# Cross-attention of a perceiver block: the next pair of heads projected within the attention steps of the present pair, keys as high and low arrays, scores as 64-row products

## The chip, the cores and the metric

The kernel runs on the eight NeuronCores of one Trainium2 chip. Two cores share one batch element: each has all 4096 context tokens and all 256 latents of that element in its keys and values, computes the cross-attention of all 256 latents, and takes 128 of them through the last layers. The metric is the device time of the slowest core in microseconds. Before the change it is 675.61 us, the median of 3 runs (674.78 to 675.74).

## The reference

```python
x = x + _L0_xattn_ref(ctx_1024, _layernorm(x), ...)   # 256 latents attend to 4096 context + 256 latent tokens
x = x + _L0_attn_ref(_layernorm(x), ...)              # self-attention, circulant projections
x = x + _L0_ffn_ref(_layernorm(x), ...)               # 16 experts, 4 chosen, and one shared
# inside _L0_xattn_ref: heads, dim_head = 16, 64
q = lat @ Wq
kv = concatenate([x, lat], axis=1) @ Wkv
dots = einsum('bhid,bhjd->bhij', q, k) * scale
attn = softmax(dots, axis=-1)
out = einsum('bhij,bhjd->bhid', attn, v)
return out @ Wout
```

Everything is float32 outside. Inside the kernel a float32 operand of a product is split in a high and a low 16-bit part, and a product is the sum of three terms: high by high, high by low, low by high.

## The kernel before, in words

The change touches the cross-attention alone (function `cross_attention`). It works on two heads at a time, so there are 8 pairs of heads (`PAIRS`), and on 256 keys at a time, so a pair has 17 steps (`NS`): 4352 tokens.

For each pair the kernel goes through two loops, one behind the other.

The projection loop (`project_step`) computes in each step the keys of 256 tokens (`key_step`: 6 products of 256 columns into `psK`), trial scores of the step before (`guess_step`: 4 products, line 678, of the high parts of 64 rows each, two heads on two halves of the array's rows), and the values of four steps back (`value_step`: 12 products of 128 columns into `psV`). ScalarE brings keys and values from PSUM to SBUF (lines 389, 390, 409, 410), VectorE takes the maximum of the trial scores over the keys (line 543) and forms one head's low part of the keys (line 525), GpSimd forms the other head's low part (line 292) and that of the values (line 307). The array `KS` holds, for each head, 64 rows of high and 64 rows of low parts, so that one product of 128 rows sums two of the three terms. The third term needs high keys against low queries. It takes the high keys from `KU`, a copy that the DMA queue of SyncE makes, and row 64 of it is a constant, against which the shift of the softmax (minus the maximum) is written as row 64 of `QB`. That is the product of 65 rows.

Between the loops the maxima are reduced to one number per query and head (lines 564, 567), turned to a row by a small product (line 755), and copied to `QB` (lines 428, 570).

The attention loop (`attend_step`) computes in each step scores (line 696: 4 products of 128 rows and 4 of 65 rows, 256 columns each), the exponentials on ScalarE (line 419), the low part of the exponentials on VectorE (640 columns, line 551) and GpSimd (384 columns, line 316), and adds to the sums over values: 8 products of the high part (`high_step`, line 707, 129 columns) and 8 of the low part (`low_step`, line 719, 65 columns). After the last step VectorE reads the sums, divides and stores them (lines 577 to 584).

All order is written by hand: each engine has its own list of instructions, and they meet at semaphores. TensorE, ScalarE, VectorE and GpSimd each work strictly in the order of their list.

## Time and profile before

| | before |
|---|---|
| median of 3 runs | 675.61 us |
| lowest and highest run | 674.78, 675.74 us |
| profiled execution: span of the slowest core (7) | 674.2 us |
| spans of all cores | 669.8 to 674.2 us |
| TensorE products, busy | 576.3 us, 85% |
| TensorE weight loads, busy | 454.3 us, 67% |
| VectorE busy | 488.2 us, 72% |
| ScalarE busy | 471.5 us, 70% |
| GpSimd busy | 468.6 us, 70% |
| first query product of cross-attention to the last exponential | 61.5 to 553.6 us |

The span is the time from the first to the last instruction of the profiled core, and the page gives no other time for that execution. The run times are 0.6 to 1.5 us above the span. Busy time of TensorE counts each product from its issue to the end of its drain, so neighbouring products overlap in it. What one product really takes from the engine is the distance between the starts of two neighbours. In a timeline a row with "x4" is four instructions merged: the start is that of the first, the length runs to the end of the last.

### The profile page before, as it was taken

Reading aid. Unit: us, or ns where it says so; the run is one execution under the profiler, and the core shown is the slowest. Engines: PE = TensorE matmul, PEld = TensorE weight load, DVE = VectorE, ACT = ScalarE, POOL = GpSimd, SP = SyncE. Lnnn points to the kernel's source line nnn. Section 1 sums busy time; section 2 is a strip of 40 time slices with the busy share of each in tenths; the row PEclk is TensorE's granted clock in tenths of the full one; section 3 lists DMA queues with packets and bytes.
Section 4 is the critical chain, followed back from the end, with each engine's and each line's share of the span. In section 5 each row is a group of like instructions: output and inputs, shape, how many; then the busy total and the mean of one; then the engine's idle time right before and its main releaser. Section 6 shows DMA issues by size and latency. Waiting matters only on the chain. (4 is left out here: it accounts for less than half of the span.)

```text
span 674.2 us, 17635 instructions; the slowest of 8 cores (669.8 to 674.2 us)
## 1 busy us (share of the span) xinstructions
PE 576.3 (85%) x6906; PEld 454.3 (67%) x6906; DVE 488.2 (72%) x746; ACT 471.5 (70%) x1003; POOL 468.6 (70%) x488
## 2 busy tenths in 40 slices
PE   0045999999999999999999999999999997695887
PEld 0034678777967886797789679877967885463454
DVE  3699885697589659767965995697589652665985
ACT  3475786697679668866976886787679673364773
POOL 6627569777967886696779678767967881341695
PEclk9996899999999999999999999999999997655899
DMA  7941910011001001100100020011001000970000
GB/s 195 324 73 54 255 43 2 6 40 26 3 20 34 17 3 35 33 2 19 36 18 2 20 49 2 6 32 34 2 21 33 18 2 1 278 237 1 0 1 8
DMA packets 25874, 33.54 MB, mean 50 GB/s; under 512 B 3904, under 2 KB 20672, under 8 KB 25024
## 3 DMA queue, kind: packets, MB, share of 16 engines
q1 hardware_dynamic: 25792, 32.41, 18.0%
q8 instruction: 55, 0.90, 0.6%
q14 instruction: 27, 0.22, 0.1%
HBM read 23.36 MB, written 0.13 MB: 35 GB/s over the span
## 5 line engine op out<-in xcount | busy, mean ns | idle before, releaser
L316 POOL TENSOR_TENSOR PL<-PR 128x384 f16<-128x384 f32 x136 | 196.5, 1451 | 12.5 <-ACT PR L419 2.0
L551 DVE TENSOR_TENSOR PL<-PR 128x640 f16<-128x640 f32 x136 | 120.9, 893 | 101.3 <-ACT PR L419 101.3
L419 ACT ACTIVATE PR<-psS 128x1024 f32<-128x1024 f32 x136 | 139.6, 1026 | 64.4 <-PE psS L696 55.9
L543 DVE TENSOR_REDUCE maxes<-psS 128x4 f32<-128x1024 f32 x136 | 165.8, 1224 | 4.0
L292 POOL TENSOR_TENSOR KS<-Kf,KS 64x256 f16<-64x256 f32 x136 | 91.5, 673 | 62.2 <-ACT Kf L390 62.1
L307 POOL TENSOR_TENSOR VP<-Vf,VP 128x256 f16<-128x256 f32 x136 | 89.0, 654 | 37.9 <-ACT VP L410 24.0
L389 ACT ACTIVATE KS<-psK 64x256 f16<-64x256 f32 x224 | 84.8, 379 | 10.7 <-PE psK L609 9.4
L707 PE MATMUL psK<-VP,PR 128*128 128x129 f16 x1088 | 84.6, 220 | 1.7 <-ACT PR L419 1.7
L696 PE MATMUL psS<-QA,KS 128*128 128x256 f16 x544 | 81.9, 273 | 2.2 <-DVE KS L525 2.2
L696 PE MATMUL psS<-QB,KU 65*128 65x256 f16 x544 | 80.6, 272 | 0.0
L707 PEld LDWEIGHTS psK<-VP,PR 128*128 128x128 bf16 x1088 | 71.2, 98 | 7.9 <-POOL VP L307 2.9
L609 PE MATMUL psV<-Wqkv_hi,XT_hi 128*128 128x128 f16 x544 | 76.1, 221 | 0.0
L609 PE MATMUL psV<-Wqkv_hi,XT_lo 128*128 128x128 f16 x544 | 74.8, 219 | 0.0
L609 PE MATMUL psV<-Wqkv_lo,XT_hi 128*128 128x128 f16 x544 | 74.8, 219 | 0.0
L409 ACT ACTIVATE Vf<-psV 128x256 f32<-128x256 f32 x136 | 52.5, 386 | 26.0 <-PE psV L609 20.1
L678 PE MATMUL psS<-KS,QA 64*128 64x256 f16 x544 | 54.0, 277 | 14.7 <-DVE maxes L543 9.4
L696 PEld LDWEIGHTS psS<-QB,KU 65*128 65x128 f16 x544 | 52.5, 97 | 6.6
L719 PE MATMUL psK<-VP,PL 128*128 128x65 f16 x1088 | 55.5, 194 | 1.4 <-POOL PL L316 1.2
L609 PEld LDWEIGHTS psV<-Wqkv_hi,XT_hi 128*128 128x128 f16 x544 | 37.7, 98 | 24.9 <-ACT VP L410 18.5
L410 ACT ACTIVATE VP<-psV 128x256 f16<-128x256 f32 x136 | 52.4, 385 | 0.0
L525 DVE SCALAR_TENSOR_TENSOR KS<-psK,KS 64x256 f16<-64x256 f32 x112 | 46.8, 418 | 4.8 <-ACT Kf L390 0.3
L696 PEld LDWEIGHTS psS<-QA,KS 128*128 128x128 f16 x544 | 44.0, 98 | 7.8 <-DVE KS L525 3.5
(258 smaller groups left out, 1055.4 us busy)
## 6 DMA issues: line engine op xcount, KB each, us to landing
W_late<-in_experts SPq DMA_DIRECT2D x11, 768.0 KB, 12.2
KU<-KS SPq DMA_DIRECT2D x64, 128.0 KB, 2.3
W_early<-in_experts SPq DMA_DIRECT2D x6, 768.0 KB, 13.4
W_early<-in_ctx SPq DMA_DIRECT2D x4, 1024.0 KB, 20.5
KS<-in_L_xattn_Wkv SPq DMA_DIRECT2D x1, 2048.0 KB, 14.6
OT<-in_L_xattn_Wq SPq DMA_DIRECT2D x1, 1024.0 KB, 8.0
Wout<-in_L_xattn_Wout SPq DMA_DIRECT2D x1, 1024.0 KB, 27.1
KU<-KS SPq DMA_DIRECT2D x16, 32.0 KB, 1.9
```

Of the source, the lines that this page charges most:

```text
L292: nc.gpsimd.tensor_tensor(KS[0:64, 1, cols], Kf[64:128, s % 2, :], KS[64:128, 1, cols], ALU.subtract).then_inc(k_lo2, 1)
L307: nc.gpsimd.tensor_tensor(vflat[:, tiles, XDH + 1:VW], Vf[:, buf, :].rearrange("p (t d) -> p t d", d=XDH), vflat[:, tiles, 0:XDH], ALU.sub ...
L316: nc.gpsimd.tensor_tensor(PL[:, buf, CUT:], PR[:, buf, CUT:], hi, ALU.subtract).then_inc(rest_pool, 1)
L389: nc.scalar.activation(KS[rows, h, s * SLOT:(s + 1) * SLOT], k[rows, :], ACT.Copy, scale=KV_DOWN)
L419: nc.scalar.activation(PR[:, buf, :], psS[:, buf, :], ACT.Exp, scale=S_SCALE).then_inc(probs, 1)
L543: nc.vector.tensor_reduce(maxes[:, ds(s, 1), :], psS[:, buf, :].rearrange("p (u n) -> p u n", u=4), AX.X, ALU.max).then_inc(guess_read, 1)
L551: nc.vector.tensor_tensor(PL[:, buf, 0:CUT], PR[:, buf, 0:CUT], hi, ALU.subtract).then_inc(rest_dve, 1)
L609: last = nc.tensor.matmul(out, w, m, start=(i == 0), stop=(i == len(pairs) - 1))
L678: last = nc.tensor.matmul(psS[:, buf, u * SLOT:(u + 1) * SLOT], QA[rows, h, i * P:(i + 1) * P], KS[rows, h, ds(s * SLOT, SLOT)], start=Tru ...
L696: last = nc.tensor.matmul(out, k, q, start=(part == 0 and t == 0), stop=(part == 1), skip_group_check=True)
L707: nc.tensor.matmul(acc[:, h, i, 0:VW], hi[:, 2 * a + 1:2 * (a + P):2], vflat[:, ds(s * 4 + t * 2 + h, 1), :], start=s < 1 and t == 0 and i ...
L719: last = nc.tensor.matmul(acc[:, h, i, 0:XDH + 1], PL[:, buf, a:a + P], vflat[:, ds(s * 4 + t * 2 + h, 1), 0:XDH + 1], start=False, stop=F ...
```

## The change

The two loops become one. There are nine stages of 17 steps (`STAGES`). In stage j the pair j is projected, and the pair j-1 is attended to. Stage 0 only projects, stage 8 only attends. In a step of stages 1 to 7, TensorE does the trial scores of the step before, the scores of the attended pair, the keys, both sums over values of the step before, and the values of two steps back. The first step of a stage carries in addition the end of the maximum, the row of shifts and the query product.

Keys are now kept as an array of high parts and an array of low parts (`KT`), 128 rows each with one head on rows 0 to 63 and the other on rows 64 to 127. One ScalarE copy makes the high parts and one VectorE instruction the low parts. The DMA copies, the array `KU` and GpSimd's part in the keys are gone. A score step is 12 products of 64 rows and 256 columns (three terms, two key tiles, two heads) and 2 products of 64 rows and 512 columns for the shift. Since three PSUM regions are now in use at once, keys, values, trial scores and scores have one buffer each in stages 1 to 7 (two each in stage 0, and two for scores in stage 8).

The diff, cut to its core:

```diff
-LATE_STEPS = [0]
-EARLY_V = NS - len(LATE_STEPS)
-LATE_V = {s: EARLY_V + i for i, s in enumerate(LATE_STEPS)}
+STAGES = PAIRS + 1
+V_LAG = 2
...
-        KS = sb("KS", [P, 2, NTOK], F16)
-        KU = sb("KU", [P, 2, NTOK], F16)
+        KT = sb("KT", [P, 2, NTOK], F16)
...
-        Kf = sb("Kf", [P, 2, SLOT], F32)
...
-        QA = sb("QA", [P, 2, NLAT], F16)
-        QB = sb("QB", [P, 2, NLAT], F16)
+        QT = sb("QT", [P, 2, 2, NLAT], F16)
+        QR = sb("QR", [P, NLAT], F16)
+        ones = sb("ones", [P, P], F16)
...
+        acc = psA[:, :, :].rearrange("p h (i v) -> p h i v", i=2)
+
+        def k_psum(n):
+
+            return psA[:, 0, 0:SLOT] if n < NS and n % 2 == 1 else psK[:, 0:SLOT]
+
+        def v_psum(n):
+            return psA[:, 1, 0:SLOT] if n < NS and n % 2 == 1 else psV[:, 0:SLOT]
+
+        def guess_buf(n):
+
+            return (n + 1) % 2 if n < NS else 1
+
+        def score_buf(m):
+
+            return (m + NS) % 2 if m >= (PAIRS - 1) * NS else 0
+
+        psT = [psS[:, g, :].rearrange("p (c n) -> p c n", c=DC) for g in range(2)]
         psO = psS[:, :, :].rearrange("p a (b n) -> p (a b) n", b=2)
 
         w_in = [sem(f"w_in{i}") for i in range(2)]
...
-                    for h in range(2):
-                        sp.dma_start(KU[0:64, h, cols], KS[64 * h:64 * h + 64, h, cols]).then_inc(k_copied, 16)
 
         @block.gpsimd
         def _(pool):
...
-            def key_step(at, s):
-                act.wait_ge(k_proj, at + s + 1)
-
-                act.wait_ge(k_lo2, AHEAD + (at if s < 2 else at + s - 1))
-                k = k_psum(s)
-                for h in range(2):
-                    rows = slice(64 * h, 64 * h + 64)
-                    nc.scalar.activation(KS[rows, h, s * SLOT:(s + 1) * SLOT], k[rows, :], ACT.Copy, scale=KV_DOWN)
-                nc.scalar.activation(Kf[64:128, s % 2, :], k[64:128, :], ACT.Copy, scale=KV_DOWN).then_inc(k_hi, 1)
...
+            def key_step(n):
+                act.wait_ge(k_proj, n + 1)
+                s = n % NS
+                nc.scalar.activation(KT[:, 0, s * SLOT:(s + 1) * SLOT], k_psum(n), ACT.Copy,
+                                     scale=KV_DOWN).then_inc(k_hi, 1)
...
+                        n = j * NS + s
+                        if s == 0 and j == 0:
+                            query_step(0)
+                        if s == 0 and j > 0:
+                            value_step(n - 2)
+                            act.wait_ge(row_sum, j)
+                            nc.scalar.copy(QR[:, :], psK[:, 0:NLAT]).then_inc(row_ready, 1)
+                            value_step(n - 1)
+                            if j < PAIRS:
+                                query_step(j)
+                        if j > 0:
+                            prob_step(n - NS)
+                        if j < PAIRS:
+                            key_step(n)
+                            if s >= V_LAG:
+                                value_step(n - V_LAG)
...
+                        n = j * NS + s
+                        if s == 0 and j == 0:
+                            query_step(0)
+                        if n > 0 and n <= PAIRS * NS:
+                            max_step(n - 1)
+                        if s == 0 and j > 0:
+                            top_step(j - 1)
+                            if j >= 2:
+                                heads_step(j - 2)
+                            if j < PAIRS:
+                                query_step(j)
+                        if j > 0:
+                            prob_step(n - NS)
+                        if j < PAIRS:
+                            key_step(n)
+                heads_step(PAIRS - 1)
...
+                def key_step(n):
+                    p, s = divmod(n, NS)
+                    if n < NS and s % 2 == 0 and s < NS - 1:
+                        wait_split(pe, s // 2 + 1, DC - 1)
+                    if n < NS:
+                        if n >= 2:
+                            pe.wait_ge(k_lo, n - 1)
+                    else:
+                        pe.wait_ge(k_lo, n)
+                        if s == 0:
+                            pe.wait_ge(row_ready, p)
+                    project(k_psum(n), p * P + INNER, slice(s * SLOT, (s + 1) * SLOT)).then_inc(k_proj, 1)
...
+                def guess_step(n):
+                    p, s = divmod(n, NS)
+                    if s == 0:
+                        pe.wait_ge(q_lo, p + 1)
+                    if n >= NS:
+                        pe.wait_ge(guess_read, n)
+                    elif n >= 2:
+                        pe.wait_ge(guess_read, n - 1)
+                    pe.wait_ge(k_hi, n + 1)
+                    for i in range(IH):
+                        for h in range(2):
+                            u = h * IH + i
+                            rows = slice(64 * h, 64 * h + 64)
+                            last = nc.tensor.matmul(psS[:, guess_buf(n), u * SLOT:(u + 1) * SLOT],
+                                                    QT[rows, p % 2, 0, i * P:(i + 1) * P],
+                                                    KT[rows, 0, ds(s * SLOT, SLOT)], start=True, stop=True)
+                    last.then_inc(guess, 1)
...
+                    p, s = divmod(m, NS)
+                    if m == (PAIRS - 1) * NS + 1:
+                        pe.wait_ge(guess_read, PAIRS * NS)
+                    elif m > (PAIRS - 1) * NS + 1:
+                        pe.wait_ge(probs, m - 1)
+                    elif m > 0:
+                        pe.wait_ge(probs, m)
+                    else:
+                        pe.wait_ge(guess_read, NS - 1)
+                    pe.wait_ge(k_lo, m + 1)
+                    for k, q in TERMS:
+                        for t in range(2):
+                            for h in range(2):
+                                rows = slice(64 * h, 64 * h + 64)
+                                nc.tensor.matmul(psS[:, score_buf(m), h * 512 + t * NLAT:h * 512 + (t + 1) * NLAT],
+                                                 KT[rows, k, ds(s * SLOT + t * P, P)], QT[rows, p % 2, q, :],
+                                                 start=(k == 0 and q == 0 and t == 0), stop=False, skip_group_check=True)
+
+                def score_shift(m):
+
+                    for h in range(2):
+                        rows = slice(64 * h, 64 * h + 64)
+                        last = nc.tensor.matmul(psS[:, score_buf(m), h * 512:(h + 1) * 512], ones[rows, :],
+                                                QR[rows, :].unsqueeze(1).broadcast_to([64, 2, NLAT]),
+                                                start=False, stop=True, skip_group_check=True)
+                    last.then_inc(scores, 1)
+
+                def shift_rows(p):
+                    pe.wait_ge(top_ready, p + 1)
+                    for i in range(IH):
+                        last = nc.tensor.matmul(psK[:, i * P:(i + 1) * P], tops[:, i, :], turner[:, :], start=True, stop=True)
+                    last.then_inc(row_sum, 1)
...
+                query_step(0)
+                for s in range(NS):
+                    if s > 0:
+                        guess_step(s - 1)
+                    key_step(s)
+                    if s >= V_LAG:
+                        value_step(s - V_LAG)
+                for j in range(1, STAGES):
+                    for s in range(NS):
+                        n = j * NS + s
+                        m = n - NS
+                        if s == 0:
+                            guess_step(n - 1)
+                            value_step(n - 2)
+                            score_main(m)
+                            if j > 1:
+                                pv_high(m - 1)
+                                pv_low(m - 1)
+                            shift_rows(j - 1)
+                            value_step(n - 1)
+                            if j < PAIRS:
+                                query_step(j)
+                            pe.wait_ge(row_ready, j)
+                            score_shift(m)
+                            if j < PAIRS:
+                                key_step(n)
+                            continue
+                        if j < PAIRS:
+                            guess_step(n - 1)
+                            score_main(m)
+                            score_shift(m)
+                            key_step(n)
+                            pv_high(m - 1)
+                            pv_low(m - 1)
+                            if s >= V_LAG:
+                                value_step(n - V_LAG)
...
+                            score_main(m)
+                            score_shift(m)
+                            pv_high(m - 1)
+                            if s >= 2:
+                                pv_low(m - 2)
+                pv_low(PAIRS * NS - 2)
+                pv_high(PAIRS * NS - 1)
+                pv_low(PAIRS * NS - 1)
```

TensorE before, a projection step of pair 0 (L609 are the key and value products, L678 the trial scores):

```order
L678 MATMUL psS<-KS,QA 128x256 x4
L609 MATMUL psV<-Wqkv_hi,XT_hi 128x128 x2
L609 MATMUL psV<-Wqkv_hi,XT_lo 128x128 x2
L609 MATMUL psV<-Wqkv_lo,XT_hi 128x128 x2
L609 MATMUL psV<-Wqkv_hi,XT_hi 128x128 x2
L609 MATMUL psV<-Wqkv_hi,XT_lo 128x128 x2
L609 MATMUL psV<-Wqkv_lo,XT_hi 128x128 x2
L609 MATMUL psK<-XT_hi,Wqkv_hi 128x256 x2
L609 MATMUL psK<-XT_lo,Wqkv_hi 128x256 x2
L609 MATMUL psK<-XT_hi,Wqkv_lo 128x256 x2
L678 MATMUL psS<-KS,QA 128x256 x4
```

That step has its 64-row products between 128-row products on either side. And before, an attention step (L696 scores, L707 and L719 the sums over values):

```order
L696 MATMUL psS<-QA,KS 128x256 x4
L696 MATMUL psS<-QB,KU 128x256 x4
L707 MATMUL psK<-VP,PR 128x129 x8
L719 MATMUL psK<-VP,PL 128x65 x8
L696 MATMUL psS<-QA,KS 128x256 x4
```

That step has no 64-row product.

Now, a step of stage 1 (L642 trial scores, L663 scores, L671 the shift, L573 keys and values, L693 and L706 the sums over values):

```order
L642 MATMUL psS<-KT,QT 128x256 x4
L663 MATMUL psS<-QT,KT 128x256 x12
L671 MATMUL psS<-QR,ones 128x512 x2
L573 MATMUL psK<-XT_hi,Wqkv_hi 128x256 x2
L573 MATMUL psK<-XT_lo,Wqkv_hi 128x256 x2
L573 MATMUL psK<-XT_hi,Wqkv_lo 128x256 x2
L693 MATMUL psA<-VP,PR 128x129 x8
L706 MATMUL psA<-VP,PL 128x65 x8
L573 MATMUL psV<-Wqkv_hi,XT_hi 128x128 x2
L573 MATMUL psV<-Wqkv_hi,XT_lo 128x128 x2
L573 MATMUL psV<-Wqkv_lo,XT_hi 128x128 x2
```

The two kinds of step stand in one list (the row after the last one here is again a value product). All 64-row products of a step (L642, L663, L671) stand together, between 128-row products.

TensorE at the change of pairs, before (queries and first keys of the next pair into psS, then the last sums of the old pair):

```order
L609 MATMUL psS<-XT_hi,Wqkv_hi 128x256 x2
L609 MATMUL psS<-XT_lo,Wqkv_hi 128x256 x2
L609 MATMUL psS<-XT_hi,Wqkv_lo 128x256 x2
L609 MATMUL psS<-XT_hi,Wqkv_hi 128x256 x2
L609 MATMUL psS<-XT_lo,Wqkv_hi 128x256 x2
L609 MATMUL psS<-XT_hi,Wqkv_lo 128x256 x2
L719 MATMUL psK<-VP,PL 128x65 x8
L707 MATMUL psK<-VP,PR 128x129 x8
L719 MATMUL psK<-VP,PL 128x65 x8
```

And now (the last values of pair 1, the queries, the shift of the first scores, the first keys of pair 2, then its first trial scores):

```order
L573 MATMUL psV<-Wqkv_lo,XT_hi 128x128 x2
L573 MATMUL psV<-Wqkv_hi,XT_hi 128x128 x2
L573 MATMUL psV<-Wqkv_hi,XT_lo 128x128 x2
L573 MATMUL psV<-Wqkv_lo,XT_hi 128x128 x2
L573 MATMUL psS<-XT_hi,Wqkv_hi 128x256 x2
L573 MATMUL psS<-XT_lo,Wqkv_hi 128x256 x2
L573 MATMUL psS<-XT_hi,Wqkv_lo 128x256 x2
L671 MATMUL psS<-QR,ones 128x512 x2
L573 MATMUL psK<-XT_hi,Wqkv_hi 128x256 x2
L573 MATMUL psK<-XT_lo,Wqkv_hi 128x256 x2
L573 MATMUL psK<-XT_hi,Wqkv_lo 128x256 x2
L642 MATMUL psS<-KT,QT 128x256 x4
```

The shift product L671 of the first step has moved behind the queries, and the trial scores L642 of the new pair follow its first keys directly.

ScalarE at the same place, before (L419 exponential, L395 query copies, L389 and L390 key copies):

```order
L419 ACTIVATE PR<-psS 128x1024
L409 ACTIVATE Vf<-psV 128x256
L410 ACTIVATE VP<-psV 128x4x64
L419 ACTIVATE PR<-psS 128x1024 x16
L395 ACTIVATE QA<-psS 64x256 x2
L389 ACTIVATE KS<-psS 64x256 x2
L390 ACTIVATE Kf<-psS 64x256
L389 ACTIVATE KS<-psV 64x256 x2
L390 ACTIVATE Kf<-psV 64x256
L389 ACTIVATE KS<-psV 64x256 x2
```

And now (L371 and L373 value copies, L391 the shift row, L359 the query copy, L380 exponential, L364 key copy):

```order
L371 ACTIVATE VP<-psV 128x4x64
L373 ACTIVATE Vf<-psV 128x256
L371 ACTIVATE VP<-psV 128x4x64
L373 ACTIVATE Vf<-psV 128x256
L391 CAST QR<-psK 128x256
L371 ACTIVATE VP<-psV 128x4x64
L373 ACTIVATE Vf<-psV 128x256
L359 ACTIVATE QT<-psS 128x256
L380 ACTIVATE PR<-psS 128x1024
L364 ACTIVATE KT<-psK 128x256
L380 ACTIVATE PR<-psS 128x1024
L364 ACTIVATE KT<-psK 128x256
```

The key copy of the new pair now stands behind an exponential of the old one.

## Rows read from the trace of the kernel before

**Rows 1.** The page: span, busy time, granted clock in 40 slices.
```profile
span 674.2 us, 17635 instructions; the slowest of 8 cores (669.8 to 674.2 us)
...
PE 576.3 (85%) x6906; PEld 454.3 (67%) x6906; DVE 488.2 (72%) x746; ACT 471.5 (70%) x1003; POOL 468.6 (70%) x488
...
PEclk9996899999999999999999999999999997655899
```

**Rows 2.** Windows of pair 2, its projection and its attention: busy time, clock.
```profile
188.00:218.00 30.00, 28.50 (x351) 20.43 (x348) 28.41 (x40) 26.26 (x78) 20.19 (x30) 1.00 0.13 30
...
218.00:248.00 30.00, 29.42 (x427) 26.59 (x428) 17.48 (x22) 19.84 (x27) 25.92 (x22) 1.00 0.05 11
```

**Rows 3.** Line views: query copies from 120 us on, exponentials.
```profile
L395 ACT ACTIVATE QA<-psS x14: 377/380/382, 127.6 to 493.4; 64x256 f16<-64x256 f32 x14
...
L419 ACT ACTIVATE PR<-psS x136: 1025/1025/1033, 101.0 to 552.6; 128x1024 f32<-128x1024 f32 x136
```

**Rows 4.** Timeline, one projection step on TensorE: start us, us.
```profile
201.00 0.39 PE L678 MATMUL psS<-KS,QA 64*128 64x256 f16 x4
...
201.32 0.28 PE L609 MATMUL psV<-Wqkv_hi,XT_hi 128*128 128x128 f16 x2
...
202.00 0.38 PE L609 MATMUL psK<-XT_hi,Wqkv_hi 128*128 128x256 f16 x2
...
202.44 0.38 PE L609 MATMUL psK<-XT_hi,Wqkv_lo 128*128 128x256 f16 x2
...
202.76 0.39 PE L678 MATMUL psS<-KS,QA 64*128 64x256 f16 x4
```

**Rows 5.** Timeline, one attention step on TensorE.
```profile
229.60 0.60 PE L696 MATMUL psS<-QA,KS 128*128 128x256 f16 x4
...
230.48 0.62 PE L707 MATMUL psK<-VP,PR 128*128 128x129 f16 x8
...
231.18 0.60 PE L696 MATMUL psS<-QA,KS 128*128 128x256 f16 x4
```

**Rows 6.** Timeline, TensorE in the self-attention.
```profile
591.37 0.42 PE L1111 MATMUL a_psS<-aK_hi,QM_lo 32*128 32x256 f16 x1
591.39 0.42 PE L1111 MATMUL a_psS<-aK_lo,QM_hi 32*128 32x256 f16 x1
591.59 0.42 PE L1111 MATMUL a_psS<-aK_hi,QM_hi 32*128 32x256 f16 x1
```

**Rows 7.** Groups of the page: busy us, mean ns, idle before.
```profile
L543 DVE TENSOR_REDUCE maxes<-psS 128x4 f32<-128x1024 f32 x136 | 165.8, 1224 | 4.0
...
L551 DVE TENSOR_TENSOR PL<-PR 128x640 f16<-128x640 f32 x136 | 120.9, 893 | 101.3 <-ACT PR L419 101.3
...
L419 ACT ACTIVATE PR<-psS 128x1024 f32<-128x1024 f32 x136 | 139.6, 1026 | 64.4 <-PE psS L696 55.9
...
L409 ACT ACTIVATE Vf<-psV 128x256 f32<-128x256 f32 x136 | 52.5, 386 | 26.0 <-PE psV L609 20.1
...
L525 DVE SCALAR_TENSOR_TENSOR KS<-psK,KS 64x256 f16<-64x256 f32 x112 | 46.8, 418 | 4.8 <-ACT Kf L390 0.3
...
L316 POOL TENSOR_TENSOR PL<-PR 128x384 f16<-128x384 f32 x136 | 196.5, 1451 | 12.5 <-ACT PR L419 2.0
...
L307 POOL TENSOR_TENSOR VP<-Vf,VP 128x256 f16<-128x256 f32 x136 | 89.0, 654 | 37.9 <-ACT VP L410 24.0
```

**Rows 8.** Timeline of VectorE at the change of loops.
```profile
286.60 1.26 DVE L551 TENSOR_TENSOR PL<-PR 128x640 f16<-128x640 f32 x1 [0.72 <-ACT PR L419]
```

**Rows 9.** Timelines, last trial scores and first exponential of pair 2.
```profile
218.10 0.39 PE L678 MATMUL psS<-KS,QA 64*128 64x256 f16 x4
...
223.08 1.03 ACT L419 ACTIVATE PR<-psS 128x1024 f32<-128x1024 f32 x1
```

**Rows 10.** Timeline of the start of the first pair.
```profile
61.44 1.66 ACT L376 ACTIVATE PR<-psV,gbs 128x512 f32<-128x512 f32 x2 [1.37 <-POOL XT_lo L286]
...
68.09 0.61 PE L678 MATMUL psS<-KS,QA 64*128 64x256 f16 x4 [3.64 <-DVE QA L533]
```

More of the change, by code:

```diff
@@ L220, in cross_attention @@
         CUT = 5 * P
-        AHEAD = 1
-        COPIES = [(0, 1), *((s, 4) for s in range(1, NS, 4))]
-        K_COPIED = 16 * 2 * len(COPIES)
         QUARTER = NTC // 4
@@ L456, in _ @@
         def _(dve):
-            nc.vector.memset(spare[:, 2:3], 0.0).then_inc(sums_read, AHEAD)
             dve.wait_ge(gb_in, 64)
```

421 lines of the change are left out of this document (139 added, 282 removed).

## The prediction

> **What bounds the kernel now.** I read the page first, then the windows, then the line views, and last the timelines, where the price of a product can be seen. On the page TensorE is busy for 576 us of 674, and no other engine for more than 488; in the slices of the cross-attention its clock stands at 9, the top [rows 1]. In the windows of one pair, TensorE has hardly any idle time in either loop, and the granted clock is 1.00, that is 2.4 GHz [rows 2]. The fourteen query copies of pairs 1 to 7, two per pair and 0.4 us apart, start between 127.6 and 493.4 us, so a pair takes (493.4 - 0.4 - 127.6) / 6 = 60.9 us; the exponentials run from 101.0 to 552.6 us [rows 3]. Eight such periods are 487 of the 674 us, and only these change.
>
> Where do 60.9 us go? A projection step begins with trial scores at 201.00 and the next at 202.76: 1.76 us. In it the values take 0.68 (201.32 to 202.00), and the keys with what follows 0.76 (202.00 to 202.76) [rows 4]. The third pair of key products starts 0.44 behind the first, so six products are 0.66, or 0.11 each, and 0.10 us passes before the trial scores. The trial scores are four products of 64 rows and the merged row is 0.39 long. One drain is about 0.27, so the second two start 0.12 behind the first two: two heads on two halves of the rows run side by side, and four products cost 0.23, not 0.44. The values start 0.32 behind, so 0.09 is lost there too. I call these two losses switches between 128-row and 64-row products, 0.095 each; the step is full with them and nothing in it is a wait for another engine. An attention step is 229.60 to 231.18, 1.58 us: 0.88 for eight score products, and 0.70 for sixteen sums over values [rows 5]. Its 65-row products follow the 128-row ones without loss. So TensorE's own work for a pair is 17 x (1.76 + 1.58) = 56.8, the queries 0.66 and four row products 0.22: 57.7 us. The other 3.2 us are waits around the changes of loops.
>
> **The change part by part.** *Scores.* Removed are eight products at 0.11 = 0.88. Added are twelve of 64 rows, which make six pairs if the heads run side by side as in the trial scores, 6 x 0.11 = 0.66, and two of 512 columns side by side, 2 x 0.11 = 0.22: again 0.88. The number of terms times columns is the same. Bounds: the trial scores show only two pairs in a row, and the second comes 0.12 behind the first [rows 4]; with 0.12 for each pair a step would be 0.06 dearer. The longest series of partial rows is in the self-attention: two groups of 32 rows, starts 0.02 apart, each group going on every 0.22 us at the low clock, which is 256 columns at 1.2 GHz [rows 6]. Weight loads do not show there. I take 0.88.
>
> *Switches.* In stages 1 to 7 trial scores, scores and shift stand together, so a step has two switches, as a projection step has now. The first step of a stage alternates more: trial scores, values, scores, sums, row, values, queries, shift, keys make three blocks of 64 rows, four switches more, 0.38 us. In stage 8 each attention step gets two switches that it does not have today: 1.58 + 0.19 = 1.77 us.
>
> *TensorE's list.* A combined step is 1.76 + 1.58 = 3.34. A stage is 17 x 3.34 = 56.8, queries 0.66, two row products instead of four 0.11, four more switches 0.38: 57.9 us, 0.2 more than now. So all that can be gained per pair is of the 3.2 us of waits.
>
> *The other engines in a combined step.* VectorE: maximum 1.22, subtraction 0.89, low keys 0.42: 2.5 us. ScalarE: exponential 1.03, three copies at 0.39: 2.2. GpSimd: subtraction 1.45 and values 0.65: 2.1 [rows 7]. All are below 3.34. The two key copies that ScalarE loses in a step, GpSimd's work on keys and the DMA copies are off the path, hidden behind TensorE's list; they are worth nothing by themselves. With single buffers the question is the chain. Set the start of the trial scores to 0. The scores run 0.23 to 0.89, the shift to 1.11, and with its drain the exponential can start at about 1.3 and ends at 2.35. The key products run 1.2 to 1.87, and their copy, behind the exponential in ScalarE's list, ends at 2.76. The next trial scores need it at 3.34: 0.5 us to spare. The next scores need the exponential at 3.57: 1.2 to spare. VectorE's subtraction ends at 3.3, the low keys at 3.7, and the next key products need them at 4.55: 0.8 to spare. Were the subtraction slowed to 1.26, as once at the change of loops [rows 8], this would still be 0.4. The low sums need GpSimd at 5.2 and have it at 3.9. So I expect no wait in the steps themselves, and that the cover holds is the first thing to be tested.
>
> *The first step of a stage.* Trial scores 0, values 0.33, scores 1.1, sums 1.87, end 2.57. The maximum ends at 1.65, the two small reductions that follow it (0.3 and 0.2, my estimate from one 256-column instruction at 0.42 [rows 7]) at 2.2, so the row product does not wait. Values to 3.35, queries to 4.0, shift 4.1 to 4.3, keys to 5.07, next trial scores possible at 5.16. ScalarE meanwhile copies values (3.55 to 4.3) and queries (to 4.7), then stands the exponential of the old pair (4.75 to 5.8), and only then the key copy (to 6.2). The trial scores of the new pair need it: a wait of 1.1 us, and 0.1 more in the step behind. Bounds: zero, if copies are overlapped better than I count, and 3.2, today's waits, if the divisions of the old pair's sums (four short VectorE instructions) come in between as well. I take 1.2, the worked chain. A stage then takes 57.9 + 1.2 = 59.1 us against 60.9: 1.8 us less, seven times 12.6. Stage 1 has no sums at its start, 0.3 more.
>
> *The ends.* Stage 8: now the first exponential comes 5.0 us behind the last trial scores [rows 9]; after the change the shift needs no wait for a second buffer and comes at about 4.3. Its sixteen further steps at 1.77 and not 1.56 (101.0 to 126.2 in pair 0 alike) cost 3.3, less about 0.9 that TensorE makes up behind the first exponential: 1.7 more in all. Stage 0: the queries now wait for the last turned tile, at 61.44 + 1.66 = 63.10 us, 1.6 us later than today's start, while today's first trial scores wait until 68.09 for VectorE anyway [rows 10]. Fewer keys are projected in that wait, and values go along two steps earlier, while the clock is still low: I take 1.6 later, between 0 and 3. What lies behind the last exponential moves as a whole.
>
> Sum on the profiled execution: 674.2 - 12.6 - 0.3 + 1.7 + 1.6 = 664.6 us of span. The runs' median is 1.4 above the span, so the forecast is **666 us**. Its own range is 661 to 671: pairs at 0.12 would cost 136 x 0.06 = 8 us, but I hold half of that for the most, since the 0.12 is also what a single product shows behind a wait.
>
> **The rivals.**
>
> *A. The cover does not hold (slower).* In stages 1 to 7 ScalarE's chain from the shift over the exponential and the key copy must close before the next trial scores. If starts behind semaphores, or several waits ahead of one product, take 0.25 us more per step than I count, in 112 steps, that is 28 us against 12.6: about 684. It decides from 0.08 us per step. For it: five semaphores are now in each step, and every buffer is single. Against it: the attention steps of today carry four such waits at no visible cost [rows 5], and 0.5 us is to spare.
>
> *B. The gain is eaten.* The changes of pair cost 3 us as today, and the switches of stage 8 come on top: 675.6 + 3.3 - 1 = about 677, within or just above no change.
>
> *C. Long series of 64-row products do not run side by side.* The scores then cost 12 x 0.11 + 2 x 0.22 = 1.76, and 0.88 more in each of 136 steps, 120 us: about 785. Against it stand the self-attention's rows, whose loads and products of two groups go on together [rows 6]. The Trainium skill (TensorE: Matmul & The Clock Gate, The mechanism) says that a weight load overlaps running products only when its row group differs. By that rule each score pair would show its load. The trace disagrees for the kernel as it is: key products of the same rows follow at 0.11 us with a load between each two [rows 4].
>
> *D. The clock falls.* If the denser list lowered the granted clock to the other level, 1.2 GHz, for a third of the seven stages (a share that I choose; behind the cross-attention the slices go down to 5 [rows 1]), TensorE's 405 us there would grow by 135: about 800. The attention loop of today is as dense for 25 us at a time, and keeps 1.00 [rows 2]. The Trainium skill (TensorE: Matmul & The Clock Gate, Seeing it yourself) states a limit of 13/16 once three cores of a die run dense products; by that estimate 57.9 us would be 71.3 and the whole about 770. The trace shows nothing of it: it would have to stand in the attention loops already.
>
> *E. Switches cost less in the new order.* If half were gone, 17 x 0.095 x 7 = 11 us more are gained: about 654. Against it: they are the same behind keys and behind trial scores [rows 4].
>
> **How the numbers follow.** Forecast 0.57, A 0.20, B 0.08, C 0.05, D 0.04, E 0.06. A change below 0.2% (1.4 us) is about what a measurement of this kernel cannot tell from none. Faster: the forecast, E, and the light end of A, 0.66. Same: the better part of B and a slice of A, 0.08. Slower: the rest, 0.26. The range leaves out C and D and a part of E: 656 to 688.
>
> **What would show it.** Right: a distance of 59 us between query copies; trial scores 3.3 us apart in the steps, with no wait of TensorE in them; 0.22 us between every second score product, and starts of the two heads within 0.01 us; 1.1 us of wait ahead of the first trial scores of a pair, released by the key copy; 1.77 us per step in the last stage. Wrong: steps of over 3.45 us (A), scores of 1.7 us (C), a clock below 1.00 in the cross-attention (D), or a start of stage 1 later than 100 us.

## The result, and the profile after

The changed kernel takes **666.9 us** (median of 4 runs, 665.79 to 668.01) against 675.56 us of the kernel before (4 runs beside it). The ratio is 0.9875, with an interval of 0.9859 to 0.9891: 1.2% faster. The forecast was 666.0 us. Medians here leave out runs in which the cores of one die ran at a visibly lower clock.

The page of the changed kernel, the lines that answer to [rows 1]:

```profile
span 666.0 us, 18567 instructions; the slowest of 8 cores (659.5 to 666.0 us)
...
PE 575.7 (86%) x7706; PEld 453.6 (68%) x7706; DVE 458.0 (69%) x721; ACT 369.3 (55%) x723; POOL 373.3 (56%) x352
...
PEclk9995899999999999999999999999999997655899
```

ScalarE and GpSimd lost about 100 us of work each, VectorE 30, and TensorE lost nothing: 575.7 us busy as before. The span is 8.2 us shorter, and the 100 us of work taken from engines that had room brought none of it directly, as the experiment without the merged loops shows below. The clock slices of the cross-attention still stand at 9.

The query copies are the beat of a stage, as in [rows 3] (minimum, median and maximum of the duration in ns, then the first and the last start in us; the copy of pair 0 lies ahead of the window):

```profile
L359 ACT ACTIVATE QT<-psS x7: 384/384/385, 101.1 to 456.0; 128x256 f16<-128x256 f32 x7
```

That is (456.0 - 101.1) / 6 = **59.15 us per stage**, where a pair took 60.9 before. The forecast was 59.1.

One combined step on TensorE (start us, length us), to be held against the projection step of [rows 4] and the attention step of [rows 5]:

```profile
250.54 0.39 PE L642 MATMUL psS<-KT,QT 64*128 64x256 f16 x4
250.77 0.82 PE L663 MATMUL psS<-QT,KT 64*128 64x256 f16 x12
251.42 0.38 PE L671 MATMUL psS<-QR,ones 64*128 64x512 f16 x2
251.73 0.39 PE L573 MATMUL psK<-XT_hi,Wqkv_hi 128*128 128x256 f16 x2
...
252.40 0.62 PE L693 MATMUL psA<-VP,PR 128*128 128x129 f16 x8
252.86 0.41 PE L706 MATMUL psA<-VP,PL 128*128 128x65 f16 x8
253.10 0.28 PE L573 MATMUL psV<-Wqkv_hi,XT_hi 128*128 128x128 f16 x2
...
253.87 0.39 PE L642 MATMUL psS<-KT,QT 64*128 64x256 f16 x4
```

The step is 253.87 - 250.54 = 3.33 us (forecast 3.34), and no row of it carries a bracket with an idle time. The twelve scores run from 250.77 to 251.42, which is 0.65 us for six pairs: two heads run side by side in every pair. From the shift (251.42) to the keys (251.73) pass 0.31 us, 0.22 of work and 0.09 of a switch. The other switch is between the last values and the trial scores.

At the change of stages TensorE waits twice. Its waits over the cross-attention (us in total, times, longest), and the rows where they stand in stage 4:

```profile
PE psS L642 <- ACT KT L364: 5.1, 7, 0.7
PE psV L573 <- ACT Vf L373: 3.0, 7, 0.4
PE psK L679 <- DVE tops L508: 0.8, 1, 0.8
```

```profile
214.69 0.39 PE L642 MATMUL psS<-KT,QT 64*128 64x256 f16 x4
215.51 0.28 PE L573 MATMUL psV<-Wqkv_hi,XT_hi 128*128 128x128 f16 x2 [0.42 <-ACT Vf L373]
...
216.28 0.83 PE L663 MATMUL psS<-QT,KT 64*128 64x256 f16 x12
...
217.76 0.27 PE L679 MATMUL psK<-turner,tops 128*128 128x128 f16 x2
...
221.16 0.40 PE L642 MATMUL psS<-KT,QT 64*128 64x256 f16 x4 [0.72 <-ACT KT L364]
```

And ScalarE at that place:

```profile
219.40 0.38 ACT L359 ACTIVATE QT<-psS 128x256 f16<-128x256 f32 x1
219.72 1.02 ACT L380 ACTIVATE PR<-psS 128x1024 f32<-128x1024 f32 x1
220.64 0.38 ACT L364 ACTIVATE KT<-psK 128x256 f16<-128x256 f32 x1
```

The key copy L364 is ready to go when the keys are (220.06 + 0.38 = 220.44), but stands behind the exponential, and the trial scores start 0.52 us behind its start. So the brackets show 0.42 + 0.72 = 1.14 us of idle time per change of stage. A bracket begins at the end of the drain before it, so what the list loses is a little more. By the starts, the values come 0.82 behind the trial scores and not 0.32 as in [rows 4], and the trial scores 1.10 behind the third pair of key products and not 0.32: 0.50 + 0.78 = 1.28 us. The 3.2 us of the kernel before are a remainder, the period less TensorE's list. Counted in the same way it is now 59.15 - (17 x 3.33 + 0.66 + 0.11 + 0.38) = 1.4 us. The row product L679 follows at 217.76 without a wait (only once, in the first change, does it wait).

### The profile page after: what moved, and what is told of

Read it like the earlier page. It is cut to its first block and busy times, and to the rows that moved or that the text cites. A ratio compares the mean times of both kernels' runs of the same rounds, so it can differ in the third digit from the quotient of the medians.

```text
span 666.0 us, 18567 instructions; the slowest of 8 cores (659.5 to 666.0 us)
## 1 busy us (share of the span) xinstructions
PE 575.7 (86%) x7706; PEld 453.6 (68%) x7706; DVE 458.0 (69%) x721; ACT 369.3 (55%) x723; POOL 373.3 (56%) x352
## 5 line engine op out<-in xcount | busy, mean ns | idle before, releaser
L380 ACT ACTIVATE PR<-psS 128x1024 f32<-128x1024 f32 x136 | 139.3, 1025 | 84.8 <-PE psS L671 84.8
L663 PE MATMUL psS<-QT,KT 64*128 64x256 f16 x1632 | 111.7, 269 | 0.0
L371 ACT ACTIVATE VP<-psV 128x256 f16<-128x256 f32 x128 | 49.8, 389 | 98.9 <-PE psV L573 98.9
L663 PEld LDWEIGHTS psS<-QT,KT 64*128 64x128 f16 x1632 | 78.6, 94 | 9.9
L693 PE MATMUL psA<-VP,PR 128*128 128x129 f16 x1088 | 84.6, 220 | 0.5 <-POOL VP L286 0.5
L693 PEld LDWEIGHTS psA<-VP,PR 128*128 128x128 bf16 x1088 | 71.2, 98 | 9.6 <-issue 6.2
L573 PE MATMUL psV<-Wqkv_hi,XT_hi 128*128 128x128 f16 x512 | 70.8, 220 | 3.0 <-ACT Vf L373 3.0
L573 PE MATMUL psV<-Wqkv_hi,XT_lo 128*128 128x128 f16 x512 | 70.6, 220 | 0.0
L573 PE MATMUL psV<-Wqkv_lo,XT_hi 128*128 128x128 f16 x512 | 70.6, 220 | 0.0
L642 PE MATMUL psS<-KT,QT 64*128 64x256 f16 x544 | 53.7, 276 | 6.8 <-ACT KT L364 5.5
L706 PE MATMUL psA<-VP,PL 128*128 128x65 f16 x1088 | 55.6, 194 | 1.1 <-POOL PL L295 1.1
L494 DVE SCALAR_TENSOR_TENSOR KT<-psK,KT 128x256 f16<-128x256 f32 x128 | 53.4, 418 | 0.6 <-ACT KT L364 0.6
L671 PE MATMUL psS<-QR,ones 64*128 64x512 f16 x272 | 51.9, 377 | 0.0
L364 ACT ACTIVATE KT<-psK 128x256 f16<-128x256 f32 x128 | 48.4, 378 | 6.0 <-PE psK L573 6.0
L573 PE MATMUL psK<-XT_hi,Wqkv_hi 128*128 128x256 f16 x256 | 50.7, 280 | 0.0
L573 PE MATMUL psK<-XT_lo,Wqkv_hi 128*128 128x256 f16 x256 | 49.4, 275 | 0.0
L573 PE MATMUL psK<-XT_hi,Wqkv_lo 128*128 128x256 f16 x256 | 49.4, 275 | 0.0
```

Source lines behind the costliest of these rows:

```text
L380: nc.scalar.activation(PR[:, m % 2, :], psS[:, score_buf(m), :], ACT.Exp, scale=S_SCALE).then_inc(probs, 1)
L494: nc.vector.scalar_tensor_tensor(KT[:, 1, cols], k_psum(n), KV_DOWN, KT[:, 0, cols], ALU.mult, ALU.subtract).then_inc(k_lo, 1)
L573: last = nc.tensor.matmul(out, w, m, start=(i == 0), stop=(i == len(pairs) - 1))
L642: last = nc.tensor.matmul(psS[:, guess_buf(n), u * SLOT:(u + 1) * SLOT], QT[rows, p % 2, 0, i * P:(i + 1) * P], KT[rows, 0, ds(s * SLOT, S ...
L663: nc.tensor.matmul(psS[:, score_buf(m), h * 512 + t * NLAT:h * 512 + (t + 1) * NLAT], KT[rows, k, ds(s * SLOT + t * P, P)], QT[rows, p % 2 ...
L671: last = nc.tensor.matmul(psS[:, score_buf(m), h * 512:(h + 1) * 512], ones[rows, :], QR[rows, :].unsqueeze(1).broadcast_to([64, 2, NLAT]) ...
```

## The experiments

**What a switch costs, by itself.** The whole sum rests on 0.095 us for each change between products of 64 rows and of 128 rows. One small product is put between the two halves of each value step of stages 1 to 7. It writes columns that nobody reads. Once it has 64 rows, once 128.

```diff
+                        if n >= NS and t == 0:
+                            nc.tensor.matmul(psV[:, 384:400], W_hi[0:64, 0, 0:P], XT_hi[0:64, 0, 0:16], start=False,
+                                             stop=False, skip_group_check=True)
```

> In each value step of stages 1 to 7 one more product of 64 rows and 16 columns stands between two groups of 128-row products; its output is not used. Theory S (a change between 128-row and 64-row products costs TensorE 0.095 us, twice per inserted product): 119 x (0.19 + about 0.02) = 25 us more than the changed kernel, about 692 us. Rival W (the 0.1 us ahead of and behind the trial scores is the reaction to the semaphores that stand there, not the change of rows): the inserted product has no wait, so 119 x 0.03 = 3 us more, about 670 us.

> The same place and columns with 128 rows: what an inserted product costs without a change of rows. Both theories: 119 x 0.03 = 3 us more, about 670 us; steps 3.36 us apart.

Measured: 692.57 us (692.03 to 692.76), ratio 1.0263 [1.0248, 1.0279], with 64 rows; 669.02 us (668.82 to 670.27), ratio 0.9919 [0.9902, 0.9936], with 128. The first kernel:

```profile
251.85 0.28 PE L573 MATMUL psV<-Wqkv_lo,XT_hi 128*128 128x128 f16 x2
252.06 0.18 PE L628 MATMUL psV<-XT_hi,Wqkv_hi 64*128 64x16 f16 x1
252.17 0.28 PE L573 MATMUL psV<-Wqkv_hi,XT_hi 128*128 128x128 f16 x2
...
252.62 0.39 PE L645 MATMUL psS<-KT,QT 64*128 64x256 f16 x4
...
256.16 0.39 PE L645 MATMUL psS<-KT,QT 64*128 64x256 f16 x4
```

The second:

```profile
250.38 0.28 PE L573 MATMUL psV<-Wqkv_lo,XT_hi 128*128 128x128 f16 x2
250.49 0.17 PE L628 MATMUL psV<-XT_hi,Wqkv_hi 128*128 128x16 f16 x1
250.52 0.27 PE L573 MATMUL psV<-Wqkv_hi,XT_hi 128*128 128x128 f16 x2
```

A pair of value products takes 0.11. With 128 rows the small product starts 0.11 behind the row above it and holds the next one up by 0.03. With 64 rows it starts 0.21 behind the row above it, and the next one follows 0.11 later. So the two switches cost about 0.10 and 0.08. By the steps it is 3.55 us (252.62 to 256.16), against 3.355 with 128 rows: 0.19 for two. The switch is real, is the price I read from [rows 4], and comes from the number of rows alone, since the two kernels differ in nothing else. Rival W, which had no price for it, falls.

**The new products without the merged loops.** Scores, keys and shift as in the changed kernel, but each pair projected in one loop and attended to in the next, as before, with two buffers each.

```diff
-                for j in range(1, STAGES):
+                for p in range(PAIRS):
+                    at = p * NS
...
+                    for s in range(1, NS):
+                        score_main(at + s)
+                        score_shift(at + s)
+                        pv_high(at + s - 1)
+                        if s >= 2:
+                            pv_low(at + s - 2)
```

> The new products, arrays and copies, but the pairs one after the other: a projection loop, then an attention loop, two buffers each, as the kernel before. It parts the change in its two halves. Theory: the 64-row scores alone add two switches to each attention step, 136 x 0.19 = 26 us against the kernel before, and the waits around the loops stay at 3 to 4 us per pair: period 64.5 us, about 703 us; then the merging alone is worth 36 us. Rival: without DMA copies and GpSimd's key work the loops start sooner behind each other and the period is below 60.9, so that half the gain comes from the new products.

Measured: 703.32 us (lowest 702.77), ratio 1.0426 [1.0405, 1.0446]. One attention step:

```profile
233.13 0.83 PE L641 MATMUL psS<-QT,KT 64*128 64x256 f16 x12
233.80 0.38 PE L649 MATMUL psS<-QR,ones 64*128 64x512 f16 x2
234.11 0.63 PE L671 MATMUL psA<-VP,PR 128*128 128x129 f16 x8
234.58 0.41 PE L684 MATMUL psA<-VP,PL 128*128 128x65 f16 x8
234.92 0.83 PE L641 MATMUL psS<-QT,KT 64*128 64x256 f16 x12
```

It is 1.79 us long, against 1.58 in [rows 5], and a pair takes 64.4 us, 3.5 more than before. This parts the change into two halves of opposite sign. The 64-row products by themselves cost 703.3 - 675.6 = 28 us, because each attention step gains two switches. Merging the loops gives back 703.3 - 666.9 = 36: two switches per pair of steps and not four (1.755 + 1.787 - 3.33 = 0.21, times 17 is 3.6 us of the 5.3 per pair). What is left, 1.7, is less waiting at the changes. TensorE's waits over the cross-attention add up to 23.3 us here:

```profile
PE psS L624 <- ACT KT L359: 7.9, 14, 0.6
PE psK L657 <- DVE tops L500: 6.1, 8, 0.8
PE psA L684 <- POOL PL L295: 5.2, 9, 0.9
PE psA L671 <- POOL VP L286: 4.1, 8, 0.5
```

In the changed kernel they are 9.6 us (the three lines shown with the result, and 0.7 us in two small ones), so 13.7 less, or 1.7 per pair. This kernel also shows what the work taken from ScalarE, GpSimd and the DMA queue was worth alone: 60.9 + 17 x 0.21 = 64.5 us per pair would be the old period with the dearer attention steps and no gain, and 64.4 is measured: a worth of about nothing.

**Do the two heads need to stand next to each other in the list?** All six score products of the one head, then all six of the other.

```diff
-                    for k, q in TERMS:
-                        for t in range(2):
-                            for h in range(2):
+                    for h in range(2):
+                        for k, q in TERMS:
+                            for t in range(2):
```

> The twelve score products in another order: all six of one head, then all six of the other, so that two heads on two halves of the rows are next to each other once instead of six times. Theory P (the pairs run side by side, and that alone keeps twelve products at 0.66 us): about 11 x 0.11 = 1.2 us instead of 0.66, steps of 3.85 us in stages 1 to 7 and 2.3 in stage 8, 136 x 0.54 = 73 us more, about 740 us. Rival: TensorE looks far enough ahead to pair them in any order, then no more than 2 us.

Measured: 696.94 us (696.55 to 697.07), ratio 1.0328 [1.031, 1.0347]: neither. The loss is 30 us and not 73. Step 3.56 us, and in it:

```profile
250.93 0.83 PE L663 MATMUL psS<-QT,KT 64*128 64x256 f16 x10
251.59 0.38 PE L671 MATMUL psS<-QR,ones 64*128 64x512 f16 x1
251.61 0.38 PE L663 MATMUL psS<-QT,KT 64*128 64x256 f16 x2
251.83 0.38 PE L671 MATMUL psS<-QR,ones 64*128 64x512 f16 x1
```

In the program's list all twelve L663 stand ahead of both L671. The trace shows a shift product started at 251.59, with two scores still to come. Product by product, the first head's scores start 0.11 apart, and the second head's first one starts 0.01 behind the first head's third, when three of the first head's are still to come. So TensorE starts products out of the list's order when their rows are free, and the side-by-side run is not lost with a wrong order, only shortened at the front and at the end.

Two more orders ask how far that reaches: two of a head at a time (the loop over the heads moved outside that over the key tiles), and three (the diff).

```diff
-                    for k, q in TERMS:
-                        for t in range(2):
-                            for h in range(2):
+                    kqt = [(k, q, t) for k, q in TERMS for t in range(2)]
+                    for part in range(2):
+                        for h in range(2):
+                            for k, q, t in kqt[3 * part:3 * part + 3]:
```

> The twelve score products go two of the one head, then two of the other, and so on, in place of one and one. Theory L (TensorE looks some products ahead and starts one of the free row half, about three places, as the starts of the run with the heads apart suggest): nothing is lost, steps of 3.33 us and about 667 us. Rival N (only neighbours in the list run side by side): products 2 and 3, 4 and 5 and so on are pairs only at the changes of head; of twelve products five pairs and two single ones are left, one product of 0.11 more per step, 136 x 0.11 = 15 us: 682.

> The twelve score products go three of the one head, three of the other, and again. Theory L (a look ahead of about three products): the fourth product starts beside the first or the second, the steps are 3.33 to 3.45 us, 667 to 680. Rival N (only neighbours pair): three pairs at the changes of head and six single products, 9 x 0.11 in place of 6 x 0.11, 0.33 more in each of 136 steps, 45 us: 712, more than the 697 of the run with the heads apart.

Measured: by three 666.04 us (lowest 665.70), ratio 0.9867 [0.985, 0.9884]; by two 664.99 and 666.49 us, two runs and so no interval, with steps of 3.33 us. By three:

```profile
250.82 0.39 PE L642 MATMUL psS<-KT,QT 64*128 64x256 f16 x4
251.04 0.82 PE L664 MATMUL psS<-QT,KT 64*128 64x256 f16 x12
251.70 0.38 PE L672 MATMUL psS<-QR,ones 64*128 64x512 f16 x2
```

The twelve products take the same 0.65 us, and they start in pairs 3 ns apart (0, 3, 109, 112, 218, 221 ns and so on), as if the list had them next to each other. Theory L holds and N falls. A look-ahead of three places hides the order fully, one of six does not. What stops it there was not tested.

The Trainium skill (TensorE: Matmul & The Clock Gate, The mechanism) says that products are strictly first in, first out, monotone in their starts. For products on different halves of the rows, these runs disagree: the row at 251.59 started ahead of two that the list has first.

**How much cover the key copy has (rival A).** One more ScalarE copy between the exponential and the key copy in each step of stages 1 to 7, small or large. Its output is not used.

```diff
...
+                if n >= NS:
+                    nc.scalar.activation(pad[:, 0:256], W_hi[:, 0, 0:256], ACT.Copy)
```

> ScalarE carries one more copy of 128x256 16-bit numbers, about 0.28 us, between the exponential and the key copy in each step of stages 1 to 7. Theory of the cover (the key copy ends 0.5 to 0.6 us ahead of the trial scores that need it): no change in the steps, at most the changes of stages, 7 x 0.3 = 2 us: 667 to 669. Rival A of the prediction (the chain from the shift to the trial scores has nothing to spare): 0.28 us in each of 112 steps, 31 us, 698.

> ScalarE carries one more copy of 128x1024 16-bit numbers, about 0.93 us, between the exponential and the key copy in each step of stages 1 to 7. In the trace of the changed kernel a key copy ends 0.6 us ahead of the trial scores that need it, and the smaller copy of 0.28 us left the steps at 3.33 us. Theory of the cover: each of the 112 steps gets 0.93 - 0.6 = 0.3 us longer, 34 us, and the changes of stages 0.9 or 1.0 more each: 705 to 710. Rival (ScalarE's list can fall behind once and then keep pace, as it is busy for only 2.2 us of 3.33): no change in the steps, 675. Rival A of the prediction (nothing to spare): 0.93 in each step, 771.

Measured: 671.99 us (lowest 670.04), ratio 0.995 [0.9934, 0.9967], for 256 columns; 714.67 us (713.39 to 716.53), ratio 1.0595 [1.0563, 1.0626], for 1024. The small one's trial scores at a change of stages, in the second step of a stage and in the third:

```profile
222.19 0.39 PE L647 MATMUL psS<-KT,QT 64*128 64x256 f16 x4 [1.03 <-ACT KT L369]
...
225.23 0.40 PE L647 MATMUL psS<-KT,QT 64*128 64x256 f16 x4 [0.32 <-ACT KT L369]
```

Its steps inside a stage stay at 3.33 us: the cover holds. But the price at the changes was underestimated. The first wait grows from 0.72 to 1.03, and a second one of 0.32 appears in the step behind it: 0.6 us per stage, not 0.3. In the large one every step waits:

```profile
252.84 0.40 PE L647 MATMUL psS<-KT,QT 64*128 64x256 f16 x4 [0.29 <-ACT KT L369]
...
256.53 0.39 PE L647 MATMUL psS<-KT,QT 64*128 64x256 f16 x4 [0.29 <-ACT KT L369]
```

3.69 us per step is 0.36 more, so of 0.93 us the cover took 0.57. That is rival A made real, and it says what was to spare: 0.57 us, where I had counted 0.5. A stage gets 66.07 - 59.15 = 6.9 us longer, seven of them 48, and 666.9 + 48 = 715 where 714.67 was measured; 705 to 710 was too low by the steps' 0.36 in place of 0.3 and by the changes.

**The two waits at the change of stages.** Scores ahead of the values in the first step (the 0.42 us), trial scores behind the scores in the second (the 0.72), and both.

```diff
                             guess_step(n - 1)
+                            score_main(m)
                             value_step(n - 2)
-                            score_main(m)
...
-                            guess_step(n - 1)
+                            if s > 1:
+                                guess_step(n - 1)
                             score_main(m)
                             score_shift(m)
+                            if s == 1:
+                                guess_step(n - 1)
```

> In the first step of stages 1 to 8 the scores stand directly behind the trial scores, ahead of the values. Two changes between 64-row and 128-row products fall away in each of 8 stages (8 x 0.19 = 1.5 us), and the 0.42 us that the values wait for the copy of the value buffer are filled with scores (8 x 0.42 = 3.4 us). Theory: 4.9 us less than 666.9, about 662. Rival: the maximum of the last trial scores is then the late one, and the row product waits for it; at most the 1.5 us of the switches remain, 665.

> In the second step of stages 1 to 7 the trial scores stand behind the scores and the shift, not ahead of them. In the changed kernel they wait 0.72 us there for the key copy, which stands behind an exponential in ScalarE's list. Theory (the wait is the cost, and 0.66 us of scores stand ready to fill it): 7 x 0.7 = 5 us less than the changed kernel's 666.9, about 662. Rival (ScalarE's and VectorE's chain is what closes the step: the maximum comes later, so the next trial scores wait instead): no gain, 666 to 667.

> Both edits of order together: scores ahead of the values in the first step of a stage, trial scores behind the scores in the second step. If the two waits (0.42 and 0.72 us) and the switches are independent: 666.9 - 5 - 4.9 = 657. Rival (what one edit saves is what the other waits for, since both lean on ScalarE's list at the change of stages): no better than the better of the two, 661 or 662.

| | us, median (lowest) | ratio to before | stage, us |
|---|---|---|---|
| changed kernel | 666.9 (665.79) | 0.9875 [0.9859, 0.9891] | 59.15 |
| scores early | 661.31 (660.49) | 0.980 [0.9786, 0.9814] | 58.55 |
| trial scores late | 664.33 (662.82) | 0.984 [0.9827, 0.9853] | 58.93 |
| both | 661.92 (660.88) | 0.9803 [0.9791, 0.9816] | 58.33 |

Scores early did what was expected: 0.60 us per change against 0.61, and 5.6 us in all by the medians, where 4.9 were forecast. (The 0.50 that the starts show for this wait and 0.19 for the switches would be 0.69; but now 0.21 and not 0.11 passes between the row product and the values behind it, 0.10 lost again.) Trial scores late gave 0.22 us per stage and not 0.72. Its TensorE waits say why:

```profile
PE psS L663 <- ACT PR L380: 2.5, 7, 0.4
PE psK L573 <- DVE KT L494: 1.2, 7, 0.2
```

The wait for the key copy is gone, but the scores drawn forward find their own two: the same exponential still reads the one score buffer (0.36 us), and the low keys come late in the step behind (0.17). 0.72 - 0.36 - 0.17 leaves 0.19. Here the rival was nearer than the theory, though it named another chain. By the length of a stage the two edits add up (0.60 + 0.22 = 0.82, and 58.33 is 0.82 below 59.15). By the time they do not: both together are no faster than scores early alone (661.9 against 661.3 us), though seven stages of 0.22 should bring 1.5 us. Where these went is told below. The kernel with scores early, and the one with both, beat the kernel before by 2.0% and the changed kernel by 0.7 to 0.8%.

## Why the prediction was right, and where it was not

**TensorE's list as the bound: right.** Its busy time did not change, and the step is 3.33 us where the sum of the two old steps was 3.34.

**Switches: right, and shown.** 0.095 us from two rows of the trace before; 0.19 for two by experiment. In stage 8 the steps are 1.785 us (forecast 1.77).

**Scores at 0.88: right.** 0.65 for six pairs and 0.22 for the shift. The bound of 0.12 per pair did not come, and rival C fell. I took it that the heads must alternate in the list for this, and that was wrong: three products of a head at a time do as well.

**Cover of the steps: right.** 0.57 us to spare measured, 0.5 counted. Rival A would have needed a chain that much longer than the one I worked out; the large copy shows what it costs then, 0.36 us per step for 0.93 more.

**Waits at the change: the size right, the split wrong, and the sum in part by luck.** I had 1.1 for the key copy and 0.1 behind it. Measured by the starts are 0.78 for the key copy (a bracket of 0.72) and 0.50 (a bracket of 0.42) for a wait that I had not seen: the values ahead of it need the single value buffer, whose two copies ScalarE starts at 214.79 and 215.07 behind values that TensorE had just finished. In the other steps the scores and keys lie between two value steps; in the first step of a stage only the trial scores do. That wait makes TensorE ready for the trial scores 5.7 us behind those of the step before (220.06 + 0.32 - 214.69), and not the 5.16 of my chain. But the key copy ends at 6.33 (221.02 - 214.69), close to the 6.2 that I had, because ScalarE's list is shorter than I counted: it starts the key copy 0.92 behind the exponential, where I had 1.05. So TensorE spent in the new wait what it no longer spent in the other. Moving the scores took the bracket of 0.42 away and so confirmed where it came from.

**The ends: two terms mis-sized, against each other.** Stage 0 was charged with 1.6 us. The first trial scores come at 66.57 us and not at 68.09 [rows 10], although the queries start later, and the last trial scores of the stage at 96.77 where 97.7 was expected: 0.7 later than before. In exchange the first exponential follows the last trial scores by 4.6 to 4.7 us, in stage 1 and in stage 8, and not by 4.3, and the sixteen steps of stage 8 take 27.8 us (515.0 to 542.8), where 16 x 1.77 - 0.9 = 27.4 was expected. These are -0.9 against +0.3 and +0.4. Up to the last exponential the forecast was 552.6 - 12.6 - 0.3 + 1.7 + 1.6 = 543.0 us, and the trace has 542.80.

**What lies behind the last exponential: wrong.** I held it unchanged. On the slowest core it is 666.0 - 542.8 = 123.2 us, against 121.6 before, so 1.6 us of the gain were lost. On core 1 of the same execution it is 661.9 - 542.7 = 119.3. The cross-attention is the same length on both (441.37 us from the first to the last exponential). Windows from the last exponential on (length, busy us and count of PE, PEld, DVE, ACT, POOL, granted clock, DMA), core 6, the slowest:

```profile
542.80:552.80 10.00, 6.72 (x59) 5.80 (x58) 2.23 (x6) 7.60 (x9) 2.24 (x2) 0.68 0.00 0
552.80:562.80 10.00, 8.56 (x31) 6.86 (x29) 1.20 (x4) 0.37 (x1) 0.30 (x2) 0.80 0.01 2
```

Core 1:

```profile
542.70:552.70 10.00, 6.56 (x68) 5.71 (x67) 2.20 (x6) 7.24 (x9) 2.21 (x2) 1.00 0.01 2
552.70:562.70 10.00, 4.55 (x22) 3.66 (x20) 4.72 (x13) 3.17 (x4) 4.25 (x6) 0.84 0.14 42
```

And core 7 of the kernel before:

```profile
552.60:562.60 10.00, 6.62 (x61) 5.52 (x59) 2.44 (x6) 7.46 (x9) 2.45 (x2) 0.78 0.01 2
562.60:572.60 10.00, 7.34 (x29) 5.95 (x27) 2.44 (x11) 1.62 (x2) 1.76 (x6) 0.88 0.00 0
```

On these three, the more of the first 10 us TensorE spent at its lower clock, the longer the rest took: 119.3 us with 1.00, 121.6 with 0.78, 123.2 with 0.68. The same holds over all cores of the 13 executions profiled here:

| granted clock in the first 10 us | cores | last exponential to the end, us |
|---|---|---|
| 1.00 | 44 | 118.8 to 119.6 |
| 0.83 | 36 | 120.2 to 120.8, and two at 118.9 and 119.0 |
| 0.76 to 0.79 | 17 | 121.5 to 122.2 |
| 0.68 or 0.69 | 7 | 123.2 to 123.3 |

That also tells where the 1.5 us of the kernel with both orders went: its cross-attention is 1.5 us shorter than with scores early (435.67 against 437.21 us), but its cores have 119.0 to 123.2 us behind the last exponential, and its slowest, core 0, has 123.2, with 0.69 in the first 10 us, where the slowest core with scores early has 121.8. The worst of eight such values goes a long way to decide which core is the slowest. So the place of the loss is shown, and that it goes with the clock. That the clock causes it is not shown by an experiment, and what decides on which core it falls early, in one program and one execution, stays open.

**The other rivals.** The clock slices stand at 9 from 83 to 549 us, so D fell; the limit of 13/16 that the Trainium skill states (TensorE: Matmul & The Clock Gate, Seeing it yourself) would read 8 in them, and the trace does not have it. B fell with 1.4 us per change by the remainder where it needed some 3, and E with the switches at their full price.

So the forecast of 666.0 and the 666.9 measured agree by the right period, and by small misses that partly cancel, which is luck: -0.2 us up to the last exponential, +1.6 behind it, and -0.5 because the median stands 0.9 us above the span and not 1.4.

## What to carry to other kernels

On TensorE, count the changes between products that use 64 rows and products that use all 128, and put all of one kind together: each change cost 0.095 us here, which turned a set of products that costs the same by its columns into 28 us of loss until the loops were merged. With TensorE as the bound, taking 100 us of work each from ScalarE and GpSimd gained nothing by itself; the gain lay in TensorE's own list and in the few waits where loops change, and those are found by going through each single buffer at that place. A wait that is filled by moving work forward is worth only what the moved work does not itself wait for.

## What the runs showed of the hardware that was not expected

- TensorE starts products of a free half of the rows ahead of the list's order. An order in groups of three is hidden fully (step 3.33 us), one in groups of six is not (3.56), and there the second head's first product overtook three of the first head's.
- A single product of 64 rows and 16 columns between 128-row products costs 0.22 us, 0.03 of which is the product.
- The same 120 us of program behind the cross-attention differ by 4 us between the cores of one execution (119.1 to 123.3), and the granted clock of their first 10 us between 1.00 and 0.68. Over 104 cores the two go together, with two exceptions.
